# Layer 4 of a graph network: the next part prepared in three pieces between groups of steps, edge weights ordered by ScalarE, node groups read from a table

### What does this kernel compute?

```python
def _L2_gnn_ref(h, e, src, dst, W, b):        # layer 3 of the kernel
    msg = h[src] * e                           # 100000 edges, 64 features, dst sorted
    summed = segment_sum(msg, dst, num_segments=n)
    cnt = segment_sum(ones, dst, num_segments=n)
    return concatenate([h, summed / maximum(cnt, 1.0)[:, None]], axis=1) @ W.T + b

def _L3_gnn_ref(x, edge_index, W_att, att_src, att_dst, ...):   # layer 4, H = 8 heads of 64
    h = (x @ W_att).reshape(n, H, D)
    a_src = einsum('nhc,hc->nh', h, att_src)
    a_dst = einsum('nhc,hc->nh', h, att_dst)
    e = a_src[src] + a_dst[dst]                # self loops are added to src, dst
    e = where(e > 0, e, 0.2 * e)
    m = segment_max(e, dst, num_segments=n)
    e = exp(e - m[dst])
    s = segment_sum(e, dst, num_segments=n)
    alpha = e / (s[dst] + 1e-16)
    out = segment_sum(alpha[:, :, None] * h[src], dst, num_segments=n)
    x1 = layer_norm(out.mean(axis=1) + bias_att + x, ...)
    return layer_norm(relu(x1 @ W1 + b1) @ W2 + b2 + x1, ...)

def reference(x, src, dst, edge_attr_64, ...):  # 3125 nodes
    h = maximum(layernorm(x), 0);  x = x + L0(h, ...)   # layer 1
    h = maximum(layernorm(x), 0);  x = x + L1(h, ...)   # layer 2
    h = maximum(layernorm(x), 0);  x = x + L2(h, edge_attr_64, ...)
    h = maximum(layernorm(x), 0);  x = x + L3(h, ...)
    return x
```

### Which lines change?

The running window is no longer packed into words: the windows of all steps are kept as a table of integers on four partitions, and every engine loads four of them into registers at a time; this holds for layers 3 and 4. In layer 4 ScalarE loads the window and place of each step and copies that tile's 8 weights to `step_att`, in the order of the steps, up to 16 groups ahead. VectorE compares the destinations of 16 steps at once (`here`) and makes the one-hots of four steps in one multiplication. `prepare` becomes `score`, `join` and `settle`; those of the next part run after the groups 4, 7 and 10 of the present one. Two sets of eight scans become two long scans, and two sets of eight operations over heads become four whole ones. The scatter of node values is issued by GpSimd in the stage before layer 4, of the 13 small gathers that followed it 12 are moved behind the first 64 row gathers, and two stores of that earlier stage are split in two.

```diff
+AHEAD = 16
+HERE = 16
+AT_LOAD = 4
+SCORED, JOINED, SETTLED = 4, 7, 10
...
-def pack_windows(v, own, windows, moves, weights, words_f, words):
-
-
-    of_word = windows.rearrange("p (n i) -> p n i", i=PACK)
-    own(v.tensor_copy(moves[:, :, 0], of_word[:, :, 0]))
-    own(v.tensor_tensor(moves[:, :, 1:PACK], of_word[:, :, 1:PACK], of_word[:, :, 0:PACK - 1], ALU.subtract))
-    for i in range(PACK):
-        last = v.memset(weights[:, i:i + 1], float(2 ** (FIELD + i - 1) if i else 1))
-    own(last)
-    own(v.tensor_tensor(moves, moves, over(weights.unsqueeze(1), tuple(moves.shape)), ALU.mult))
-    own(v.tensor_reduce(words_f, moves, AX.X, ALU.add))
-    return v.tensor_copy(words, words_f)
+def keep_windows(v, windows, table):
+
+    each = table.shape[1]
+    for i in range(4):
+        last = v.tensor_copy(table[32 * i:32 * i + 1, :], windows[32 * i:32 * i + 1, i * each:(i + 1) * each])
+    return last
...
-        if k % PACK == 0:
-            _, values = self.nc.values_load_multi_w_load_instructions(
-                self.words[0:1, k // PACK:k // PACK + 1], engines=[self.kind], min_val=0, max_val=2 ** (FIELD + PACK - 1) - 1,
-                skip_runtime_bounds_check_because="pack_windows makes words of FIELD + PACK - 1 bits")
-            self.word = values[0]
-            self.now = self.engine.snap(self.word & (2 ** FIELD - 1)).with_bounds(min_val=0, max_val=self.count - 1)
-        else:
-            moved = (self.word >> (FIELD + k % PACK - 1)) & 1
-            self.now = self.engine.snap(self.now + moved).with_bounds(min_val=0, max_val=self.count - 1)
-        return self.now
+        each = self.words.shape[1]
+        row, i = 32 * (k // each), k % each
+        if i % AT_LOAD == 0:
+            _, self.values = self.nc.values_load_multi_w_load_instructions(
+                self.words[row:row + 1, i:i + AT_LOAD], engines=[self.kind], min_val=0, max_val=self.count - 1,
+                skip_runtime_bounds_check_because="the table holds windows, which are under count")
+        return self.values[i % AT_LOAD]
...
-            sp.wait_ge(written, 80)
+            sp.wait_ge(written, 112)
+
+        @block.gpsimd
+        def _(pool):
+            pool.wait_ge(values_ready, 1)
+            for w in range(W):
+                pool.indirect_dma_start(m.firsts[:, :], bass.IndirectOffsetOnAxis(ap=m.first_edge[:, w:w + 1], axis=0),
+                                        m.values3[:, w, :], None).then_inc(m.scattered, 16)
...
+        step_att, here = s.sb("step_att", [TILE, AHEAD, STEPS, H]), s.sb("here", [TILE, HERE, J])
...
-            for w in range(W):
-                pool.indirect_dma_start(m.firsts[:, :], bass.IndirectOffsetOnAxis(ap=m.first_edge[:, w:w + 1], axis=0),
-                                        m.values3[:, w, :], None).then_inc(scattered, 16)
-            for p in range(NP):
+            def tile_firsts(p, landed):
                 n = part_tiles(p)
                 pool.indirect_dma_start(tile_first[0:n, p, :], None, m.node_values[:, :],
-                                        bass.IndirectOffsetOnAxis(ap=m.first_tile[0:n, p:p + 1], axis=0)).then_inc(firsts_in, 16)
+                                        bass.IndirectOffsetOnAxis(ap=m.first_tile[0:n, p:p + 1], axis=0)).then_inc(landed, 16)
+            tile_firsts(0, first_in)
             for t in range(TILES):
+                if t == PART:
+                    for p in range(1, NP):
+                        tile_firsts(p, firsts_in)
...
-            def prepare(p):
+            unpack = Unpack(nc, nc.vector, mybir.EngineType.DVE, m.words3, NW)
+
+            def score(p):
...
-                own(v.tensor_scalar(gate[N_, :], same[N_, :], -1.0, FAR, ALU.add, ALU.mult))
+                own(v.tensor_scalar(gate[N_, 0:H * TILE].rearrange("p (h e) -> p h e", h=H),
+                                    over(same[N_, :].unsqueeze(1), (n, H, TILE)), -1.0, FAR, ALU.add, ALU.mult))
+                dve.wait_ge(raw_in, 16 * (p + 1))
...
-                for h in range(H):
-                    last = v.tensor_tensor_scan(near[N_, h, :], gate[N_, 0:TILE], top[N_, h, :], -FAR, ALU.add, ALU.max)
-                own(last)
-                for h in range(H):
-                    last = v.tensor_tensor_scan(top[N_, h, ::-1], gate[N_, 1:TILE + 1][:, ::-1], near[N_, h, ::-1], -FAR,
-                                                ALU.add, ALU.max)
-                own(last)
+                flat_top, flat_near = top[N_, :, :].rearrange("p h e -> p (h e)"), spare[N_, :]
+                own(v.tensor_tensor_scan(flat_near, gate[N_, 0:H * TILE], flat_top, -FAR, ALU.add, ALU.max))
+                own(v.tensor_tensor_scan(flat_top[:, ::-1], gate[N_, 1:H * TILE + 1][:, ::-1], flat_near[:, ::-1], -FAR,
+                                         ALU.add, ALU.max))
...
+            def join(p):
...
+            def settle(p):
...
-                for h in range(H):
-                    last = v.scalar_tensor_tensor(top[N_, h, :], in_first[N_, :], first_last[N_, 0, h:h + 1], top[N_, h, :],
-                                                  ALU.add, ALU.max)
-                own(last)
-                for h in range(H):
-                    last = v.scalar_tensor_tensor(top[N_, h, :], in_last[N_, :], first_last[N_, 1, h:h + 1], top[N_, h, :],
-                                                  ALU.add, ALU.max)
+                for a, inside in enumerate((in_first, in_last)):
+                    own(v.tensor_tensor(near[N_, :, :], over(inside[N_, :].unsqueeze(1), (n, H, TILE)),
+                                        over(first_last[N_, a, :].unsqueeze(2), (n, H, TILE)), ALU.add))
+                    last = v.tensor_tensor(top[N_, :, :], near[N_, :, :], top[N_, :, :], ALU.max)
+                    if a == 0:
+                        own(last)
...
             def build(g):
                 if g >= 3:
                     dve.wait_ge(sums_ready, g - 2)
-                for k in steps_of(g):
-                    windows[k] = unpack.window(k)
-                    last = v.scalar_tensor_tensor(
-                        hot[g % 3][:, k - STEPS * g, :, :], over(m.window_iota[:, :].unsqueeze(1), (TILE, H, J)), m.rel3[:, k:k + 1],
-                        over(att[:, bass.ds(unpack.place(k, windows[k], RING3), 1), :].rearrange("p a h -> p (a h)").unsqueeze(2), (TILE, H, J)),
-                        ALU.is_equal, ALU.mult)
-                last.then_inc(hot_ready, 1)
+                o, n = STEPS * g % HERE, len(steps_of(g))
+                if o == 0:
+                    ahead = min(HERE, KJ - STEPS * g)
+                    v.tensor_tensor(here[:, 0:ahead, :], over(m.rel3[:, STEPS * g:STEPS * g + ahead].unsqueeze(2), (TILE, ahead, J)),
+                                    over(m.window_iota[:, :].unsqueeze(1), (TILE, ahead, J)), ALU.is_equal).then_inc(here_ready, 1)
+                    dve.wait_ge(here_ready, STEPS * g // HERE + 1)
+                dve.wait_ge(step_ready, g + 1)
+                v.tensor_tensor(hot[g % 3][:, 0:n, :, :], over(here[:, o:o + n, :].unsqueeze(2), (TILE, n, H, J)),
+                                over(step_att[:, g % AHEAD, 0:n, :].unsqueeze(3), (TILE, n, H, J)), ALU.mult).then_inc(hot_ready, 1)
 
             def accumulate(g):
                 dve.wait_ge(sums_ready, g + 1)
@@ -1809,23 +1820,31 @@
                     i = k - STEPS * g
                     if k:
                         dve.wait_ge(acc_ready, k)
-                    here = m.acc[:, bass.ds(windows.pop(k), 1), :].rearrange("p a f -> p (a f)")
-                    v.scalar_tensor_tensor(here, here, factor[:, k:k + 1], sum_ps[g % 4][:, i * (F + 1):(i + 1) * (F + 1)],
+                    window = m.acc[:, bass.ds(unpack.window(k), 1), :].rearrange("p a f -> p (a f)")
+                    v.scalar_tensor_tensor(window, window, factor[:, k:k + 1], sum_ps[g % 4][:, i * (F + 1):(i + 1) * (F + 1)],
                                            ALU.mult, ALU.add).then_inc(acc_ready, 1)
...
+            score(0)
+            join(0)
+            settle(0)
             for p in range(NP):
-                prepare(p)
-                dve.wait_ge(att_ready, p + 1)
-                for g in part_groups(p):
+                for i, g in enumerate(part_groups(p)):
                     build(g)
                     if g >= 2:
                         accumulate(g - 2)
+                    if p + 1 < NP and i == SCORED:
+                        score(p + 1)
+                    if p + 1 < NP and i == JOINED:
+                        join(p + 1)
+                    if p + 1 < NP and i == SETTLED:
+                        settle(p + 1)
...
+            turn_far(0)
+            chain_ends(0)
+            bring_back(0)
+            turn_att(0)
             for p in range(NP):
-                turn_far(p)
-                chain(p)
-                turn_att(p)
-                for g in part_groups(p):
+                for i, g in enumerate(part_groups(p)):
                     sums(g)
```

(85 more changed lines are left out.)

### What did one profiled run look like?

How to read it: one execution, slowest core, us unless ns; L and a number is a source line. 1 busy time by engine, 2 the same in 40 slices (tenths; PEclk the granted TensorE clock), 3 DMA queues, 4 the chain that set the end, 5 groups by cost and what they waited for, 6 DMA issues and landing times. The chain is left out here.

```text
span 6348.8 us, 64840 instructions
## 1 busy us (share of the span) xinstructions
PE 3449.5 (54%) x14332; PEld 2213.2 (35%) x14332; DVE 3683.7 (58%) x7613; ACT 2010.3 (32%) x3008; POOL 2199.8 (35%) x2086
## 2 busy tenths in 40 slices
PE   5666599999999988852333333500024233333455
PEld 3555444444444434531223333400023222222343
DVE  6999899999999981011333222411156444455576
ACT  5999788878878770000000000000000000000000
POOL 0000033333333330016656666167712434451200
PEclk8999899999999998975555555555555555555556
DMA  2555544444444439651114211021100111110011
GB/s 81 162 163 163 159 111 118 115 112 120 108 116 113 113 88 210 140 118 37 40 38 87 46 44 44 12 32 35 27 11 20 25 26 24 25 27 15 2 27 39
DMA packets 546239, 474.72 MB, mean 75 GB/s; under 512 B 185725, under 2 KB 439688, under 8 KB 545037
## 3 DMA queue, kind: packets, MB, share of 16 engines
q1 hardware_dynamic: 493675, 416.13, 25.9%
q0 software_dynamic: 52288, 55.34, 4.3%
HBM read 351.39 MB, written 119.84 MB: 74 GB/s over the span
## 5 line engine op out<-in xcount | busy, mean ns | idle before, releaser
L819 PE MATMUL l_sum_ps<-arena,sums 125*65 125x500 f32 (+1 forms) x2600 | 1139.4, 576 | 9.9 <-ACT arena L780 4.8
L1707 POOL DMA_INDIRECT l_rows<-table,tile_src x782 | 766.5, 980 | 818.5 <-PE l_sum_ps L1880 567.2
L1880 PE MATMUL l_sum_ps<-l_rows,l_hot 128*128 x1962 | 525.0, 433 | 899.0 <-DVE l_hot L1800 572.2
L1135 POOL DMA_INDIRECT l_rows<-hidden_rows,tile_src x782 | 781.6, 1000 | 399.8 <-issue 227.7
L698 POOL COPY arena<-arena 125x750 f32<-125x750 f32 (+1 forms) x400 | 541.7, 1358 | 891.5 <-PE l_count_ps L808 857.4
L1196 PE MATMUL l_sum_ps<-l_rows,l_hot 128*125 x1612 | 421.5, 421 | 776.0 <-issue 699.1
L717 DVE SCALAR_TENSOR_TENSOR arena<-arena,far_past 125x750 f32<-125x750 f32 (+1 forms) x800 | 803.0, 1044 | 16.7 <-DMA arena<-score_rows 16.7
L764 ACT ACTIVATE arena<-arena,far_left 125x750 f32<-125x750 f32 (+1 forms) x800 | 713.3, 939 | 282.8 <-DVE arena L717 282.8
L1880 PEld LDWEIGHTS l_sum_ps<-l_rows,l_hot 128*128 128x128 f32 x1962 | 459.4, 321 | 964.5 <-issue 946.5
L728 DVE SCALAR_TENSOR_TENSOR arena<-arena,l_count_ps 125x750 f32<-125x750 f32 (+1 forms) x800 | 735.2, 960 | 97.3 <-ACT arena L769 48.8
L1800 DVE SCALAR_TENSOR_TENSOR l_hot<-window_iota,rel,l_att 128x128 f32<-128x128 f32 x981 | 332.5, 352 | 594.4 <-issue 578.9
(11 more groups left out here) (445 smaller groups left out, 3073.0 us busy)
## 6 DMA issues: line engine op xcount, KB each, us to landing
arena<-counts SPq DMA_DIRECT2D x300, 328.1 KB
counts<-arena SPq DMA_DIRECT2D x324, 284.4 KB
arena<-counts SPq DMA_DIRECT2D x21, 2843.8 KB
arena<-counts SPq DMA_DIRECT2D x100, 382.8 KB
l_attr<-edge_attr_in SPq DMA_DIRECT2D x97, 256.0 KB
arena<-score_rows SPq DMA_DIRECT2D x24, 732.4 KB
l_rows<-hidden_rows,tile_src POOLq DMA_INDIRECT x782
l_rows<-table,tile_src POOLq DMA_INDIRECT x782
```

Source lines behind the costliest of these rows:

```text
L819: last = nc.tensor.matmul(sum_ps[0:F + 1, c, 0:hi - lo], h_one[:, w, :], z[k % ZS][:, lo:hi], start=(w == 0), stop=(w == W - 1))
L1135: pool.indirect_dma_start(rows[:, b % RING, t, :], None, m.hidden_rows[:, :], bass.IndirectOffsetOnAxis(ap=m.tile_src[:, k:k + 1], axis=0) ...
L1707: pool.indirect_dma_start(rows[:, t % RING3, :], None, m.table3[:, :], bass.IndirectOffsetOnAxis(ap=m.tile_src[:, t:t + 1], axis=0)).then_ ...
L1880: last = nc.tensor.matmul(sum_ps[g % 4][:, i * (F + 1):(i + 1) * (F + 1)], hot[g % 3][:, i, :, :].rearrange("p h j -> p (h j)"), rows[:, b ...
```

### How fast was the old version?

| stretch of the trace, us | what runs there | PE busy | DVE busy | ACT busy | POOL busy | granted clock |
|---|---|---|---|---|---|---|
| 2700 to 3300 | layer 3 | 226.86 | 161.46 | 6.18 | 299.70 | 0.59 |
| 3300 to 3900 | layer 3 | 221.94 | 177.91 | 0.00 | 410.16 | 0.50 |
| 4200 to 4400 | layer 4, first gathers and part 0 | 10.35 | 26.88 | 4.15 | 152.11 | 0.50 |
| 4936 to 5051 | layer 4, one part | 33.12 | 60.21 | 4.15 | 58.04 | 0.51 |
| 5166 to 5900 | layer 4, later parts | 240.41 | 366.73 | 24.88 | 292.62 | 0.50 |
| 5955 to 6105 | layer 4, after the last part was prepared | 78.52 | 87.32 | 0.00 | 25.36 | 0.50 |

### Did it help?

The edit saved 7.1% of the run time.

| | median, us | lowest to highest, us | ratio to before, 95% interval |
|---|---|---|---|
| before, run beside it (4 runs) | 6298.60 | 6286.37 to 6303.27 | |
| after (4 runs) | 5855.08 | 5825.86 to 5875.97 | 0.9295 [0.9251, 0.934] |

The change takes 443.5 us off. 5700 us were predicted, 5450 to 6030 us as the range. The two profiled executions lie further apart than the medians: 6350.57 us before and 5825.86 us after. So the stages of the two traces differ by 525 us in all, some 80 us more than the medians, and single terms taken from them are that uncertain together.

What follows compares the result with a forecast made beforehand. VectorE was taken to set layer 4's pace, with GpSimd the limit after the change; 510 us from twelve parts, 35 us from earlier gathers and 60 us in layer 3 sum to 605 us, giving 5700 us, range 5450 to 6030 us.

Steps and rivals of the forecast that it cites:

- VectorE's register work: Layer 4: the one-hots' register work moves to nearly idle ScalarE; VectorE then needs 72 us per part, 12 us of it issue.
- one pace for all parts: Layer 4: parts follow each other every 132.6 us, paced by VectorE; at 90 us each, twelve parts give back 510 us.
- GpSimd as the limit of the later parts: Layer 4: 64 gathers take 82 us per part, above VectorE's 72 us; 90 us allowed for TensorE and ScalarE stalls.
- the earlier start of the gathers: Before layer 4's row gathers: scatters issued earlier and gathers moved back start them some 35 us sooner.
- shorter register work: Layer 3: GpSimd idles 400 us, 228 us its own issue; a third of the other 172 us may return, 60 us.
- The way to a slower kernel: Layer 4: ScalarE's 981 copies at 2.5 to 3 us take 2600 us; time ends near 7000 us; slower given 0.03.

### Why the prediction had the direction right and the gain too large

**What made the kernel faster.** Outside the long run of gathers that opens layer 4, VectorE's register work left the path, as the prediction said. In layer 4 VectorE executed 4641 register and semaphore instructions before and 1778 after, and a part without gathers beside it fell from 77 to 60 us. By the runs, the table of windows alone takes off 171 us (6122.58 against 6293.24 us), some 72 us of it in layer 3 by the trace, so that about 100 us fall to layer 4, where the prediction counted on ScalarE's copies and not on the table; taking the preparation's three pieces together again costs 120 us (5975.48 against 5855.08 us); giving the one-hots of single steps back to VectorE, without ScalarE's copies, costs 94 us (5948.84 us). The earlier scatter is read from the traces alone: the first gather of layer 4 starts 95.9 us after the last addition of layer 3 instead of 134.6 us, 39 us sooner. These four make 424 of the 443.5 us; that they add up so closely is no proof that they are independent. The long scans give little: 4.56 instead of 5.26 us for a part, 9 us over 13 parts.

**The step that missed: one pace for all parts.** The prediction divided the 1591 us between the first and the last part's preparation by 12, called it 132.6 us a part set by VectorE, and put 90 us in its place everywhere, 510 us in all. The two traces show 1591.0 and 1272.3 us, 318.7 us in all. The average hid three kinds of part. In the kernel before, the first took 373 us, the second and third 77 us each, and most of the others 118 to 136 us, with nearly the same VectorE work in the first and the second (59.48 and 59.59 us busy). After the change the first two take 176 and 225 us, the parts without gathers 60 us, and the others 94 to 105 us (each from one part's mark on VectorE to the next). Against 90 us each, the first two took 221 us more, the seven others with gathers beside them 55 us more, and the three with few or none 89 us less.

**The main cause of the shortfall: gathers issued in a row nearly stop the other engines.** For the first 320 tiles GpSimd waits for nobody and issues a gather every 1.26 us. In that stretch ScalarE took 1.40 us for a copy that takes 0.2 us otherwise, and a group of four steps took 22.4 us where VectorE's work is 2.06 us. Before the change a group took 23.8 us there: VectorE's register instructions took 0.70 us each and held it, while TensorE's signal that the sums are there came 15 us and more ahead of the additions. After the change the additions start 0.5 us behind that signal, and the signals come 22.4 us apart. With the table alone, and with the preparation in one piece, a group took 22.4 us there as well. So work taken off VectorE could give back little more than 1.4 us a group in this stretch. The first two parts took 451 us before and 401 us after (the first stretch after holds only 64 matmuls, the others 152), against 2 x 90 us allowed. Two runs show the cause. With 128 more gathers that no engine waits for, the second part grew from 225 to 384 us, 159 us for 161 us of gathers, and the kernel from 5855.08 to 6009.45 us. With the same gathers spread out from tile 128 on, the first two parts took 211 us instead of 401, the two behind them 190 instead of 120, and the kernel 5740.66 us. On this reading of stretches the Trainium skill, page "Perfetto Trace Analysis", section "Optimization Strategy", says: "Sometimes, kernels have multiple regimes, where the most-contended engine changes over time." The trace agrees: parts with the same work take 60, 98 or 225 us by what GpSimd does beside them.

**GpSimd as the limit of the later parts.** The prediction set 64 x (0.98 + 0.30) = 82 us as the floor and 90 us with stalls. The floor is right: 64 gathers at 1.26 us take 80 us. The parts took 94 to 105 us, since GpSimd still waits for sums (213.6 us over the layer, 161.8 of them one wait from 4514 to 4676 us), and VectorE's additions wait for TensorE's signal beside the gathers (gaps of 11.25 and 15.67 us in one part, each ended 0.5 us behind the signal). A part without gathers takes 60 us, so the gathers cost a part about 37 us though they use neither TensorE nor VectorE.

**The smaller terms.** 35 us were predicted for the earlier start of the gathers; the traces show 38.7 us. In layer 3, 60 us were predicted for shorter register work; between its first and last addition the traces show 1216.9 us before, 1132.9 us after and 1144.6 us with the table alone, so 72 to 84 us. The prediction gave nothing to two further stretches, from the first gather to the first part's mark and from the last part's mark to the end, which are 28.6 and 43.3 us shorter; as the pieces of a preparation now lie elsewhere among the groups, some of that is a shift of the marks. It is luck that these gains made up part of the 191 us by which the parts fell short of the 510 us. The way to a slower kernel, 981 copies at 2.5 to 3 us each on ScalarE, showed only while gathers ran in a row, and smaller: 1.40 us a copy, 2.80 us for one behind a load of windows. Over the layer ScalarE's copies are 176 us busy and 473 us idle before them, and VectorE waited 19.1 us for them.

**What stays open.** TensorE's matmuls of three groups were over at 4212.6 us by the modelled ends of the trace, but the signals that let VectorE add the second and the third came at 4248.80 and 4271.20 us. Whether the matmuls ran that late or only their signals did was not settled, nor why the signals come 22.4 us apart beside the gathers, nor why the gathers slow the issue of other engines. TensorE's granted clock is 0.50, the level of 1.2 GHz, in all the stretches of layer 4 compared here, so it has no share in these differences.

### What carries over to other kernels?

Before a pace is divided out of a stage, lay equal pieces of work beside each other and compare their times with their busy times: where one takes four times as long for the same busy time, the cheaper instructions of a change buy nothing there. A stretch of back-to-back gathers was a cost to the other engines here and not only to GpSimd; the same 782 gathers with a wait every 8 from early on took 114 us less by the medians. Packing several register values into one word to save loads lost here: one load of four ready values replaced a shift, an and and an addition for each step, and that alone was worth 171 us.

### What did the runs show of the hardware that was not expected?

- While GpSimd issued gathers without a pause, register instructions that followed each other on VectorE (before) and on ScalarE (after) took 0.70 us each, where the medians are 45 to 65 ns otherwise; a copy on ScalarE then started every 1.40 us. VectorE's register instructions right behind a long wait took 57 ns in the same stretch (after the change, at 4227 us). Beside most runs of 16 or 24 gathers the slow stretch started 4 to 8 us after the first gather and ended 1 to 3 us after the last; behind the long run at the start of layer 4 it went on for some 25 us (on VectorE until 4656 us before, with the last gather at 4632.0; on ScalarE until 4540 us after, with the last gather at 4513.8). In the kernel before, VectorE had 491 register and semaphore instructions of 0.64 us or more in layer 4, after the change none; ScalarE has 282 among its 1637.
- A load of four words into registers took 0.31 to 0.34 us (medians of ScalarE and VectorE in layer 4 after the change); four copies with the load and all else took 0.85 us. The Trainium skill, page "DMA: Bandwidth & Descriptors", section "Latency and other measured facts", gives a `tensor_load` a floor of about 600 ns. The trace here is below that, and the measurement decides.
